# Setup of a conditioned residual block and LSTM: x1 and the first block's input projections made chunk by chunk with the last factor of W2

## The chip, the cores and the metric

One core of one Trainium2 chip runs the whole program. The metric is the device time of one execution in microseconds (us); the kernel before has a median of 2510.31 us over 3 runs. The profiler records one execution apart from these.

## The reference, cut to what matters

```python
# conditioned low-rank block: x (8, 512, 512), ada_emb (8, 512), RANK = 8
c = (ada_emb - mu) / jnp.sqrt(var + LN_EPS) * ln_gamma + ln_beta
h = gelu(c @ W1 + bias1)
w = h @ W2 + bias2                                # W2 (512, 16384)
a1, b1, a2, b2 = [t.reshape(B, D, R) for t in jnp.split(w, 4, axis=-1)]
u = einsum('btd,bdr->btr', x, a2)
mid = gelu(x @ base_down + einsum('btr,blr->btl', u, b2))
v = einsum('blr,btl->btr', b1, mid)
out = mid @ base_up.T + einsum('bkr,btr->btk', a1, v)
x1 = x + (x + out)                                # 2 x + out
# LSTM over T = 512 steps, then a residual
xW = x1 @ Wx + b                                  # b added per gate
for t in range(T):
    a = xW[:, t] + prev_h @ Wh                    # gates i, f, o, g
    next_c = f * prev_c + i * g
    next_h = o * tanh(next_c)
return x1 + hs
```

W2 has four factors. For x1, only `a1` is needed after `v`; everything that the LSTM takes from a token passes through x1 and `Wx`.

## The kernel before, in words

**Setup.** W2 is 32 MB in float32 and does not fit in SBUF. SyncE loads it in 16 chunks of 2 MB (`load_w2`, L259), four for each factor, into four buffers `w2_sb0` to `w2_sb3` (w_sb in the profile, as the trailing digits and the 2 are left out of names). The order of factors is 2 (a2), 3 (b2), 0 (a1), 1 (b1), the rounds r = 0 to 3. A buffer is loaded again when TensorE has counted `ada_mm[dc]` for it. `ada_products` (L399) multiplies one chunk: 16 matmuls of the program, 32 in the profile, since a float32 matmul shows as two. Its products land in `ps_ada`; VectorE turns them with a stream transpose (`ada_turn`, L654) and adds bias2 (`ada_store`, L660), and `ada_taken[dc]` counts the chunks stored.

Where a factor is needed by rows, `turn_rows` (L430) turns its four chunks on TensorE and VectorE copies the bank (L761 for b2, L768 for a1).

**First block of 16 tokens.** Between the rounds TensorE makes the first block's `u`, `mid` and, in `ps_rec1`, the part of x1 that needs only `mid` and base_up (L564 to L567). After round 3 come `v` (L573 to L576), the four low-rank matmuls that end x1 (L578, L579), a transpose of the next block of x (`flip_x(1)`, L581), and then eight projection pieces `wx0` to `wx7` (`prep`, L584), each 32 program matmuls. `by_columns` (L438) is the helper: four matmuls, one for each group of 32 columns, which run side by side. The pieces alternate between the two banks `ps_prep0` and `ps_prep1`; VectorE adds the gate bias and writes `xw[0]` (L690), and a bank is used again when `prep_taken` says so. Chunk c of x1 is rows 128c to 128c + 127 of its 512 features; a projection sums over the four chunks.

**Recurrence.** 512 steps (`step`, L540, on TensorE). Each has 96 bfloat16 matmuls with Wh, in three parts, into `ps_rec0` and `ps_rec1` (L523); VectorE turns and sums them with `xw` (L696, L701), ScalarE and VectorE make gates, cell and state (L708 to L727), and the new state releases the next step's matmuls. While that chain runs TensorE does the same preparation for the block of tokens 16 steps ahead, in 16 slots (`prep`, L460). `prep_taken` counts 16 units taken in each block.

**What sets the order.** Each engine runs its own list in the order written; semaphores alone tie them. There is no planner. Names: `pool_region` holds W1 and later x1 of two blocks, x and `mid`, each transposed; `ps_mid` is `ps_y`; `ps_flip` is `ps_ada1`; the gates read `ps_ada0` and tanh of the cell is written to `ps_turn`.

Of the kernel before, what the change touches and what calls it, by code (L numbers as in the profile page):

```python
# [28 lines left out]
P = 128  # L29
# [39 lines left out]
def cond_residual_lstm(nc, x, cond, base_up, base_down, ln_gamma, ln_beta, w1, bias1, w2, bias2,  # L69
# [14 lines left out]
    with ExitStack() as ctx:  # L84
# [82 lines left out]
        first_banks = ps_rec  # L167

# [20 lines left out]
        wx_doubled, bias_doubled = sem("wx_doubled"), sem("bias_doubled")  # L189

# [47 lines left out]
        def _(sp):  # L238
# [58 lines left out]
        def _(act):  # L297
# [54 lines left out]

            turn_x(1)
# [22 lines left out]
        def _(pe):  # L376
# [68 lines left out]
            def low_rank_matmul(i, bank, weights, rhs, rank_weights, rank_rhs, rank_taken, together=False):  # L445
# [130 lines left out]
            last.then_inc(prep_mm, V_SLOT - MID_SLOT)  # L576
            pe.wait_ge(rows_ready, 2)
            for l in range(KC):  # L578
                last = low_rank_matmul(l * (KC + 1) + KC, *x1_args)  # L579
            last.then_inc(prep_mm, X1_SLOT - V_SLOT)  # L580
            flip_x(1, ps_flip)  # L581
# [11 lines left out]
        def _(dve):  # L593
# [221 lines left out]
```

## Time and profile before

| | |
|---|---|
| median of 3 runs | 2510.31 us |
| the three runs | 2506.6, 2510.31, 2512.61 us |
| the profiled execution, own time | 2508.11 us |
| its span, first to last instruction | 2506.3 us |
| TensorE, busy | 2350.2 us, 94% |
| VectorE, busy | 1868.9 us, 75% |
| ScalarE, busy | 499.9 us, 20% |
| GpSimd, busy | 36.7 us, 1% |
| mean granted TensorE clock | 0.987 of full |
| HBM read, written | 53.67 MB, 8.39 MB |

The span is cut into 40 slices on the page, of some 63 us each. The setup takes a little over two of them, and the DMA engines are at 9 tenths in those two only. A time inside the span is given from its start. Shares of busy time are means over the setup and the 512 steps, which have different limits, so a change in the setup is read from the stretch around its place.

### The profile page before, as it was taken

What the parts mean: (1) busy time and instruction counts of PE and PEld (TensorE: products, weight loads), DVE (VectorE), ACT (ScalarE), POOL (GpSimd) and SP (SyncE); (2) the same over time, 40 slices, a digit from 0 to 9 for tenths busy, and PEclk for the clock granted to TensorE, in tenths of its full rate; (3) what the DMA queues carried; (4) which work ended last, traced back from release to release, by engine and by line L of the source; (5) the groups of instructions that cost most, each with busy time, mean ns of one, the idle gap of its engine ahead of it and who ended that gap; (6) DMA issues with size and microseconds to landing.
All of it is one profiled execution on the core that took longest, in us unless ns stands there. A gap on an engine that the chain in (4) does not pass through costs nothing.

```text
span 2506.3 us, 168661 instructions
## 1 busy us (share of the span) xinstructions
PE 2350.2 (94%) x78753; PEld 2089.3 (83%) x78753; DVE 1868.9 (75%) x8102; ACT 499.9 (20%) x2178; POOL 36.7 (1%) x20
## 2 busy tenths in 40 slices
PE   4699999999999999999999999999999999999997
PEld 2388888888888888888888888888888888888886
DVE  3167777777778777777777777777777777777776
ACT  2211211212121122121121221212211111222111
POOL 3200000000000000000000000000000000000000
PEclk8799999999999999999999999999999999999999
DMA  9900000000000000000000000000000000000000
GB/s 378 356 9 13 13 5 12 13 13 13 13 11 7 13 13 13 13 13 9 8 13 13 13 13 13 7 11 13 13 13 13 11 7 13 13 13 13 9 8 7
DMA packets 30629, 72.88 MB, mean 29 GB/s; under 512 B 10756, under 2 KB 10976, under 8 KB 28904
## 3 DMA queue, kind: packets, MB, share of 16 engines
q1 hardware_dynamic: 25176, 51.18, 6.1%
q8 instruction: 615, 10.08, 1.7%
q10 hardware_dynamic: 4496, 10.65, 1.1%
q14 instruction: 86, 0.70, 0.1%
q0 software_dynamic: 256, 0.26, 0.0%
HBM read 53.67 MB, written 8.39 MB: 25 GB/s over the span
## 4 chain that ended last, share of the span: by engine, by line
PE 74%; DVE 20%; DMA 2%; issue 2%; POOL 1%; ACT 1%; ACTq 0%; DVEq 0%
PE ps_rec L523 57%; PE ps_prep L442 8%; PE ps_y L442 7%; DVE xw L696 6%; DVE ps_ada L701 4%; DVE w_sb L708 3%; DVE h_sb L723 2%; DVE gates L713 2%; DMA xw<-in_L_cond_Wh_dram 2%; DVE h_sb L718 1%; DVE h_sb L727 1%; PE ps_ada L442 1%; DMA w_sb<-in_L_cond_W_dram 1%; PE ps_ada L504 1%; POOL xw L290 0%
## 5 line engine op out<-in xcount | busy, mean ns | idle before, releaser
L523 PE MATMUL ps_rec<-wh_parts,h_sb 128*32 128x256 bf16 x49152 | 1449.8, 273 | 91.9 <-DVE h_sb L727 85.7
L523 PEld LDWEIGHTS ps_rec<-wh_parts,h_sb 128*32 128x32 bf16 x49152 | 1225.2, 97 | 301.0 <-DVE h_sb L727 218.3
L696 DVE STREAM_TRANSPOSE xw<-ps_rec 128x256 f32<-128x256 f32 x1024 | 469.2, 458 | 304.2 <-PE ps_rec L523 275.6
L442 PE MATMUL ps_prep<-pool_region,wx_sb 128*32 128x128 f32 x16384 | 502.4, 273 | 1.0 <-issue 0.7
L358 ACT ACTIVATE gates<-ps_ada 128x64 f32<-128x64 f32 x1024 | 229.2, 224 | 1369.0 <-DVE ps_ada L701 1350.7
L442 PEld LDWEIGHTS ps_prep<-pool_region,wx_sb 128*32 128x32 f32 x16384 | 453.4, 110 | 5.2 <-issue 3.6
L701 DVE TENSOR_REDUCE ps_ada<-xw 128x64 f32<-128x256 f32 x1024 | 435.2, 425 | 17.6
L361 ACT ACTIVATE ps_turn<-gates 128x16 f32<-128x16 f32 x1024 | 191.8, 187 | 531.3 <-DVE gates L713 531.3
L718 DVE SCALAR_TENSOR_TENSOR h_sb<-gates,ps_turn 128x16 f32<-128x16 f32 x1024 | 188.6, 184 | 129.5 <-ACT ps_turn L361 129.5
L723 DVE TENSOR_TENSOR h_sb<-h_sb 128x16 f32<-128x16 f32 x1024 | 199.6, 195 | 35.5
L727 DVE TENSOR_TENSOR h_sb<-h_sb 128x16 f32<-128x16 f32 x1024 | 192.2, 188 | 17.4
L713 DVE SCALAR_TENSOR_TENSOR gates<-w_sb 128x16 f32<-128x16 f32 x1024 | 179.2, 175 | 17.6
L708 DVE SCALAR_TENSOR_TENSOR w_sb<-gates 128x32 f32<-128x32 f32 x1024 | 175.0, 171 | 0.0
L690 DVE TENSOR_TENSOR xw<-ps_prep,vecs_t 128x256 f32<-128x256 f32 x256 | 154.9, 605 | 10.9 <-PE ps_prep L442 10.9
L442 PE MATMUL ps_y<-pool_region,down_sb 128*32 128x128 f32 x4096 | 145.3, 273 | 1.7 <-issue 1.7
L442 PE MATMUL ps_y<-pool_region,up_t 128*32 128x128 f32 x3968 | 137.4, 273 | 0.0
L442 PEld LDWEIGHTS ps_y<-pool_region,down_sb 128*32 128x32 f32 x4096 | 114.3, 110 | 2.1 <-issue 1.9
L442 PEld LDWEIGHTS ps_y<-pool_region,up_t 128*32 128x32 f32 x3968 | 111.8, 110 | 0.8 <-issue 0.5
L746 DVE SCALAR_TENSOR_TENSOR w_sb<-h_sb,pool_region 128x32 f32<-128x32 f32 x512 | 104.2, 203 | 0.0
L408 PE MATMUL ps_ada<-w_sb,hid_t 128*32 128x256 f32 x512 | 46.8, 534 | 37.3 <-DMA w_sb<-in_L_cond_W_dram 35.1
L657 DVE STREAM_TRANSPOSE ada_raw<-ps_ada 128x256 f32<-128x256 f32 x16 | 7.2, 450 | 86.6 <-PE ps_ada L408 86.6
L408 PEld LDWEIGHTS ps_ada<-w_sb,hid_t 128*32 128x32 f32 x512 | 19.5, 146 | 62.2 <-DMA w_sb<-in_L_cond_W_dram 42.1
(90 smaller groups left out, 608.8 us busy)
## 6 DMA issues: line engine op xcount, KB each, us to landing
w_sb<-in_L_cond_W_dram SPq DMA_DIRECT2D x16, 2048.0 KB, 23.2
out_dram<-w_sb SPq DMA_DIRECT2D x256, 32.0 KB, 2.3
x_sb<-in_x_dram SPq DMA_DIRECT2D x248, 32.0 KB, 2.5
xw<-in_L_cond_Wh_dram ACTq DMA_DIRECT2D x4, 1024.0 KB, 13.4
wx_sb<-in_L_cond_Wx_dram ACTq DMA_DIRECT2D x4, 1024.0 KB, 12.4
pool_region<-in_L_cond_W_dram SPq DMA_DIRECT2D x1, 1024.0 KB, 6.4
wx_sb<-in_L_cond_base_up_dram ACTq DMA_DIRECT2D x1, 1024.0 KB, 27.1
down_sb<-in_L_cond_base_down_dram ACTq DMA_DIRECT2D x1, 1024.0 KB, 22.7
```

The costliest lines, as they stand in the source:

```text
L358: nc.scalar.activation(gates[nh][:, 0:GATES * HG], inputs[nh], ACT.Tanh, scale=0.5).then_inc(gates_done[nh], 1)
L361: nc.scalar.activation(tanh_c[nh], gates[nh][:, GATES * HG:], ACT.Tanh, scale=0.5).then_inc(tanh_c_done[nh], 1)
L442: last = nc_mm(dst[cols], weights[:, cols], rhs, start=start, stop=stop, tile_position=(0, GROUP * g))
L523: last = nc_mm(ps_rec[nh][GROUP * j:GROUP * j + GROUP, 0:GATES * HU], h_bits[:, c, :, 1], rhs[:, :, u0:u0 + HU], start=(first and w == 0), ...
L690: last = tt(dst, src, bias, ALU.add)
L696: nc.vector.transpose(xw[par][:, nh, :, :, s:s + LEAD], ps_rec[nh][:, 0:GATES * HU]).then_inc(turn_done[nh], 1)
L701: nc.vector.tensor_reduce(inputs[nh].rearrange("p (k b) -> p k b", b=B), xw[par][:, nh, :, :, s + 1:s + 1 + LEAD], AX.X, ALU.add).then_inc ...
L708: stt(prods[nh], g[:, 0:2 * HG], 1.0, g[:, 3 * HG:5 * HG], ALU.add, ALU.mult).then_inc(prods_done[nh], 1)
L713: stt(gates[nh][:, 4 * HG:], prods[nh][:, HG:], 0.5, prods[nh][:, 0:HG], ALU.mult, ALU.add).then_inc(c_done[nh], 1)
L718: stt(h2[nh], by_chunk(gates[nh][:, 2 * HG:3 * HG]), 1.0, by_chunk(tanh_c[nh]), ALU.add, ALU.mult).then_inc(h_full[nh], 1)
L723: tt(rest1[nh], h2[nh], h2_hi[nh], ALU.subtract).then_inc(h_rest[nh], 1)
L727: tt(rest2[nh], rest1[nh], rest1_hi[nh], ALU.subtract).then_inc(h_ready[nh], 1)
```

## The change

Six things, all in the setup except the last:

1. The load order of the last two factors is swapped: round 2 is now factor 1 (b1), round 3 is factor 0 (a1).
2. `v` is made after the first chunk of round 3 instead of after the fourth. VectorE then writes 2x plus the base_up part as a first x1 (one instruction of 128x512).
3. For each chunk c of a1, `first_x1(c)`: TensorE turns that chunk alone into `ps_prep1`, VectorE copies 64x128 of it, TensorE does the four low-rank matmuls of chunk c, and VectorE adds them to x1 chunk c (128x128).
4. `first_wx(c)`: the part of all eight projection pieces that needs x1 chunk c, 64 program matmuls, into four banks `ps_rec0`, `ps_prep0`, `ps_y`, `ps_turn`, two pieces in each. The banks stay open over the four chunks.
5. VectorE takes banks 0 and 2 with four instructions of 128x256; ScalarE takes banks 1 and 3 with eight of 128x128. `flip_x(1)` moves behind the last projections, and the recurrence waits for `rec_clear` (bank 0 taken).
6. In each later block, the first `u` matmul also waits for `prep_taken` to reach the block's start.

```diff
-            for q in range(2):
+            for r, q in ((2, 1), (3, 0)):
                 for dc in range(KC):
-                    sp.wait_ge(ada_mm[dc], q + 2)
+                    sp.wait_ge(ada_mm[dc], r)
                     load_w2(dc, q)
...
+            def first_projections(i):
+
+                act.wait_ge(prep_mm, V_SLOT + 2 + i)
+                for piece in (2 * i, 2 * i + 1):
+                    nh, g = divmod(piece, GATES)
+                    for c in range(HC):
+                        col = (piece % 2 * HC + c) * TOK
+                        nc.scalar.activation(xw[0][:, nh, g * HC + c, :, LEAD:].rearrange("p b t -> p t b"),
+                                             first_wx_banks[i][:, col:col + TOK].rearrange("p (t b) -> p t b", b=B),
+                                             ACT.Identity, bias=gate_bias[:, nh, g, c:c + 1]).then_inc(prep_taken, 1)
...
+            for i in (1, 3):
+                first_projections(i)
             turn_x(1)
...
                             pe.wait_ge(x_turned, m16 // BT + 1)
+                            if m16:
+                                pe.wait_ge(prep_taken, m16)
...
             ada_matrix(2)
             ada_products(3, 0)
-            turn_rows(0, ps_prep[1], 3)
-            for dc in range(1, KC):
-                ada_products(3, dc)
...
+            def first_x1(c):
+
+                pe.wait_ge(ada_taken[c], 4)
+                turn(ps_prep[1][0:BR, c * P:c * P + P], ada[:, 0, c, :], ident[:]).then_inc(rows_turned, 1)
+                pe.wait_ge(rows_ready, c + 2)
+                by_columns(first_banks[1][:, c * TOK:c * TOK + TOK], a1_t[:, c * P:c * P + P], v_m, start=True,
+                           stop=True).then_inc(x1_mm, 1)
...
+                for i, bank in enumerate(first_wx_banks):
+                    for k in range(2 * HC):
+                        nh, g = divmod(2 * i + k // HC, GATES)
+                        col = g * D + (HC * nh + k % HC) * P
+                        last = by_columns(bank[:, k * TOK:k * TOK + TOK], wx_sb[:, c, col:col + P], x1_t[0][:, c],
+                                          start=(c == 0 and k == 0), stop=(c == KC - 1 and k == 2 * HC - 1))
...
+            first_x1(0)
+            ada_products(3, 1)
+            first_wx(0)
+            first_x1(1)
+            ada_products(3, 2)
+            first_wx(1)
+            first_x1(2)
+            ada_products(3, 3)
+            first_wx(2)
+            first_x1(3)
+            first_wx(3)
+            flip_x(1, ps_flip)
+            pe.wait_ge(rec_clear, 1)
...
+            dve.wait_ge(prep_taken, TAKEN["x1"] + 8 + 3)
+            nc.vector.memset(stat[:, 0:1], 0.0).then_inc(prep_taken, BT - TAKEN["x1"] - 8 - 3)
```

TensorE's list around round 3, before. L408 is a chunk's products, L435 the turn of a1, L575 `v`, and the first L442 ends x1.

```order
L435 MATMUL ps_prep<-ident,ada 64x128 x3
L408 MATMUL ps_ada<-w_sb,hid_t 32x256 [waits ada_turned3,w2_loaded1]
L408 MATMUL ps_ada<-w_sb,hid_t 32x256 x15
L408 MATMUL ps_ada<-w_sb,hid_t 32x256 [waits ada_turned0,w2_loaded2]
L408 MATMUL ps_ada<-w_sb,hid_t 32x256 x15
L408 MATMUL ps_ada<-w_sb,hid_t 32x256 [waits ada_turned1,w2_loaded3]
L408 MATMUL ps_ada<-w_sb,hid_t 32x256 x15
L575 MATMUL ps_rec<-pool_region,ada 64x128 [waits ada_taken0]
```

The same list now, from `v` (L591) to the products of the chunk after next. Line numbers are those of the changed file: L425 is the products, L597 the turn of one chunk, L459 is `by_columns`.

```order
L591 MATMUL ps_rec<-pool_region,ada 64x128 [waits ada_taken3]
L597 MATMUL ps_prep<-ident,ada 64x128 [waits x1_done,prep_taken,ada_taken0,wx_doubled,wx_loaded]
L459 MATMUL ps_rec<-v_m,a_t 32x128 [waits rows_ready]
L459 MATMUL ps_rec<-v_m,a_t 32x128 x3
L425 MATMUL ps_ada<-w_sb,hid_t 32x256 [waits ada_turned3,w2_loaded1]
L425 MATMUL ps_ada<-w_sb,hid_t 32x256 x15
L459 MATMUL ps_rec<-pool_region,wx_sb 32x128 [waits x1_done]
L459 MATMUL ps_rec<-pool_region,wx_sb 32x128 x15
L459 MATMUL ps_prep<-pool_region,wx_sb 32x128 x16
L459 MATMUL ps_y<-pool_region,wx_sb 32x128 x16
L459 MATMUL ps_turn<-pool_region,wx_sb 32x128 x16
L597 MATMUL ps_prep<-ident,ada 64x128 [waits ada_taken1]
```

A quarter of the projections now stands between the products of one chunk and the turn of that chunk, and each turn waits for VectorE twice before the next products.

VectorE's list from the last bias add of round 3 to the first step, before:

```order
L665 TENSOR_TENSOR ada<-ada_raw,bias_sb 128x64 [waits ada_turned3]
L679 TENSOR_TENSOR v_m<-ps_rec,mask 64x128 [waits prep_mm,wh_scaled]
L682 SCALAR_TENSOR_TENSOR pool_region<-pool_region,ps_rec 128x512 [waits x_turned,prep_mm]
L690 TENSOR_TENSOR xw<-ps_prep,vecs_t 128x2x16x8 [waits prep_mm] x8
L696 STREAM_TRANSPOSE xw<-ps_rec 128x64x4 [waits rec_mm0,prep_taken]
```

and now, where L713 is that bias add, L822 the copy of one chunk of a1, L825 the add to x1, and L835 takes two banks:

```order
L713 TENSOR_TENSOR ada<-ada_raw,bias_sb 128x64 [waits ada_turned3]
L822 COPY a_t<-ps_prep 64x128 [waits rows_turned]
L825 TENSOR_TENSOR pool_region<-pool_region,ps_rec 128x128 [waits x1_done,x1_mm]
L835 TENSOR_TENSOR xw<-ps_rec,vecs_t 128x2x16x8 [waits prep_mm,wh_split,wh_scaled]
L835 TENSOR_TENSOR xw<-ps_rec,vecs_t 128x2x16x8
L835 TENSOR_TENSOR xw<-ps_y,vecs_t 128x2x16x8 [waits prep_mm]
L835 TENSOR_TENSOR xw<-ps_y,vecs_t 128x2x16x8
L845 MEMSET stat 8x1 [waits prep_taken]
L744 STREAM_TRANSPOSE xw<-ps_rec 128x64x4 [waits rec_mm0,prep_taken]
```

Four of the eight adds into `xw` have left VectorE's list, and a wait for ScalarE's share (at L845) stands ahead of the first step.

## Rows read from the trace of the kernel before

**Rows 1.** The page's head and its first section, the busy engines.

```profile
span 2506.3 us, 168661 instructions
PE 2350.2 (94%) x78753; PEld 2089.3 (83%) x78753; DVE 1868.9 (75%) x8102; ACT 499.9 (20%) x2178; POOL 36.7 (1%) x20
```

**Rows 2.** Chain that ended last, in order of time: start us, us, what.

```profile
100.86 20.09 DMA w_sb<-in_L_cond_W_dram
120.99 3.33 PE ps_ada L408 x32
...
128.11 14.71 PE ps_prep L442 x509
...
147.77 2.85 PE ps_rec L523 x86
...
152.35 2.85 PE ps_rec L523 x96
```

**Rows 3.** Timeline of TensorE, round 3 to the first step: start, us, instructions [idle before].

```profile
104.49 3.64 PE L408 MATMUL ps_ada<-w_sb,hid_t 128*32 128x256 f32 x32 [3.70 <-DMA w_sb<-in_L_cond_W_dram]
...
109.82 3.64 PE L408 MATMUL ps_ada<-w_sb,hid_t 128*32 128x256 f32 x32 [0.70 <-DMA w_sb<-in_L_cond_W_dram]
115.18 1.93 PE L408 MATMUL ps_ada<-w_sb,hid_t 128*32 128x256 f32 x32 [1.71 <-DMA w_sb<-in_L_cond_W_dram]
120.99 3.33 PE L408 MATMUL ps_ada<-w_sb,hid_t 128*32 128x256 f32 x32 [3.88 <-DMA w_sb<-in_L_cond_W_dram]
124.25 1.34 PE L575 MATMUL ps_rec<-pool_region,ada 128*64 128x128 f32 x8
...
127.15 0.66 PE L495 MATMUL ps_ada<-ident,x_sb 128*128 128x128 f32 x4
...
142.55 0.27 PE L523 MATMUL ps_rec<-wh_parts,h_sb 128*32 128x256 bf16 x1
```

**Rows 4.** Timeline of TensorE, from the turn of b2 to round 2.

```profile
77.10 0.60 PE L435 MATMUL ps_prep<-ident,ada 128*64 128x128 f32 x4 [0.93 <-DVE ada L665]
78.48 1.08 PE L442 MATMUL ps_rec<-pool_region,ada 128*32 128x128 f32 x32 [0.78 <-DVE b_t L761]
...
84.67 1.08 PE L442 MATMUL ps_y<-pool_region,down_sb 128*32 128x128 f32 x32 [1.66 <-issue]
...
87.40 6.49 PE L442 MATMUL ps_rec<-pool_region,up_t 128*32 128x128 f32 x128 [1.43 <-ACT pool_region L316]
93.71 7.08 PE L408 MATMUL ps_ada<-w_sb,hid_t 128*32 128x256 f32 x128
```

**Rows 5.** Timeline of VectorE: a copy at 77.74, and the stretch after the last chunk.

```profile
77.74 0.68 DVE L761 COPY b_t<-ps_prep 64x512 f32<-64x512 f32 x1 [0.78 <-PE ps_prep L435]
...
124.40 0.45 DVE L657 STREAM_TRANSPOSE ada_raw<-ps_ada 128x256 f32<-128x256 f32 x1 [6.52 <-PE ps_ada L408]
124.89 0.22 DVE L665 TENSOR_TENSOR ada<-ada_raw,bias_sb 128x64 f32<-128x64 f32 x1
125.71 0.28 DVE L679 TENSOR_TENSOR v_m<-ps_rec,mask 64x128 f32<-64x128 f32 x1 [0.59 <-PE ps_rec L575]
127.28 0.69 DVE L682 SCALAR_TENSOR_TENSOR pool_region<-pool_region,ps_rec 128x512 f32<-128x512 f32 x1 [1.29 <-PE ps_rec L442]
...
145.15 0.45 DVE L696 STREAM_TRANSPOSE xw<-ps_rec 128x256 f32<-128x256 f32 x1 [1.49 <-PE ps_rec L523]
```

**Rows 6.** Windows: stretch, us, busy of PE, PEld, DVE, ACT, POOL; PEclk, DMA share, GB/s.

```profile
87.40:93.00 5.60, 5.60 (x108) 5.19 (x112) 0.00 (x0) 0.00 (x0) 3.61 (x1) 0.50 1.02 413
...
109.80:113.50 3.70, 3.64 (x32) 1.36 (x32) 0.04 (x1) 0.00 (x0) 0.00 (x0) 0.50 1.01 399
115.20:117.10 1.90, 1.90 (x32) 0.91 (x32) 0.00 (x0) 0.00 (x0) 0.00 (x0) 1.00 1.02 414
...
121.00:123.90 2.90, 2.90 (x28) 1.38 (x32) 0.00 (x0) 0.00 (x0) 0.00 (x0) 0.50 0.00 1
```

**Rows 7.** Groups by line, shapes apart: xcount, busy us, mean ns, idle before.

```profile
L690 DVE TENSOR_TENSOR xw<-ps_prep,vecs_t 128x256 f32<-128x256 f32 x8 | 4.8, 602 | 10.9 <-PE ps_prep L442 10.9
...
L358 ACT ACTIVATE gates<-ps_ada 128x64 f32<-128x64 f32 x1024 | 229.2, 224 | 1369.0 <-DVE ps_ada L701 1350.7
...
L316 ACT ACTIVATE pool_region<-ps_y 128x512 f32<-128x512 f32 x32 | 18.6, 582 | 0.0
```

More of the change, by code:

```diff
@@ L167, in cond_residual_lstm @@
         first_banks = ps_rec
+        first_wx_banks = ps_rec[0], ps_prep[0], ps_y, ps_turn
         cond_loaded, small_loaded, consts_loaded = sem("cond_loaded"), sem("small_loaded"), sem("consts_loaded")
@@ L189, in cond_residual_lstm @@
         wx_doubled, bias_doubled = sem("wx_doubled"), sem("bias_doubled")
+        x1_mm, x1_done, rec_clear = sem("x1_mm"), sem("x1_done"), sem("rec_clear")
         prep_mm, prep_taken = sem("prep_mm"), sem("prep_taken")
@@ L443, in by_columns, with low_rank_matmul @@
                 return last
-            def low_rank_matmul(i, bank, weights, rhs, rank_weights, rank_rhs, rank_taken, together=False):
+            def low_rank_matmul(i, bank, weights, rhs, rank_weights, rank_rhs, rank_taken):
                 l, c = divmod(i, KC + 1)
@@ L453, in low_rank_matmul @@
                 if c < KC:
-                    return by_columns(dst, weights[:, c, cols], rhs[:, c], start=(c == 0 and not (together and l)), stop=False)
+                    return by_columns(dst, weights[:, c, cols], rhs[:, c], start=(c == 0), stop=False)
                 if l == 0:
                     pe.wait_ge(prep_taken, rank_taken)
-                return by_columns(dst, rank_weights[:, cols], rank_rhs, start=False,
-                             stop=(l == KC - 1 or not together))
+                return by_columns(dst, rank_weights[:, cols], rank_rhs, start=False, stop=True)
             def prep(m16, k, par, banks=rank_x1_banks):
@@ L563, in _ @@
             pe.wait_ge(prep_taken, TAKEN["mid"])
-            x1_args = first_banks[1], up_t, mid_t, a1_t, v_m, TAKEN["v"], True
             for l in range(KC):
                 for c in range(KC):
-                    low_rank_matmul(l * (KC + 1) + c, *x1_args)
+                    last = by_columns(first_banks[1][:, l * TOK:l * TOK + TOK], up_t[:, c, l * P:l * P + P], mid_t[:, c],
+                                      start=(c == 0), stop=(c == KC - 1))
+            last.then_inc(x1_mm, 1)
@@ L578, in _ @@
[L578 to L581, printed above, removed]
+            def first_x1(c):
[4 more added lines that the diff above has]
+                           stop=True).then_inc(x1_mm, 1)
@@ new lines, in first_wx @@
+            def first_wx(c):
+                if c < KC - 1:
+                    pe.wait_ge(x1_done, c + 2)
+                else:
+                    pe.wait_ge(prep_taken, TAKEN["x1"])
+                for i, bank in enumerate(first_wx_banks):
[4 more added lines that the diff above has]
+                                          start=(c == 0 and k == 0), stop=(c == KC - 1 and k == 2 * HC - 1))
+                    if c == KC - 1:
+                        last.then_inc(prep_mm, 1 if i < len(first_wx_banks) - 1 else BT - V_SLOT - len(first_wx_banks))
@@ L582, in _ @@
             pe.wait_ge(wx_loaded, 16 * KC)
             pe.wait_ge(wx_doubled, KC)
-            for k in range(X1_SLOT + 1, BT):
-                prep(0, k, 0)
+            pe.wait_ge(prep_taken, TAKEN["v"])
+            pe.wait_ge(x1_done, 1)
+            first_x1(0)
[8 more added lines that the diff above has]
+            first_x1(3)
```

40 lines of the change are left out of this document (30 added, 10 removed).

## The prediction

> **What bounds the kernel now.** I began with the page's head: TensorE is busy for 94% of 2506.3 us [rows 1]. That mean hides the setup, so I went on to the chain of waits in order of time [rows 2]. The reader is to see three stretches in it. Up to 120.99 us the chain rests on a DMA, the last 2 MB chunk of W2. From there to about 142.9 us it is TensorE nearly alone: 3.33 us for the chunk's products, the small steps that end x1, and 14.71 us for the projections. After that the steps follow each other at 152.35 - 147.77 = 4.58 us. The change touches only the middle stretch and TensorE's order before it. Whatever it takes off the start of step 0 comes off the whole, since 512 x 4.58 = 2345 us follow unchanged.
>
> The timeline of TensorE shows where there is room [rows 3]. It waits 3.70, 0.70, 1.71 and 3.88 us for the four chunks of round 3, 10.0 us together. In the windows the granted clock is 0.50 of full (1.2 GHz) at 109.8 to 113.5 and again at 121.0 to 123.9, and 1.00 (2.4 GHz) at 115.2 to 117.1 [rows 6]. The same 32 matmuls take 3.64, 3.33 and 1.93 us there [rows 3]. So on the path 3.33 - 1.93 = 1.4 us are paid for TensorE having stood idle 3.88 us just before.
>
> The Trainium skill, "TensorE: Matmul & The Clock Gate", section "Loop structure matters more than you think", says the same in general: a long DMA wait between bursts of matmuls drops the engine to its low rate, dense work keeps the high one. By that rule the last products cost 1.8 to 1.9 us once projections fill the gaps, and the trace agrees.
>
> **Rates that I use.** Products of a chunk at full clock: 7.08 / 4 = 1.77 us [rows 4]; at half clock 3.42 us to the start of the next thing (8 groups of 0.43), 3.64 to its end [rows 3]. A quarter of the projections is 128 profile matmuls: 14.71 / 4 = 3.68 us at full clock [rows 2]; at half clock 108 of the same shape began in 5.60 us [rows 6], so 128 take 6.6 us. A `by_columns` of 8 profile matmuls passes in 3.68 / 16 = 0.23 us (0.43 until its result is out: the modelled end is some 0.2 later).
>
> **The hand-over of one chunk** (turn, copy, low-rank matmuls) stands nowhere in the trace at this size. The nearest is b2: turn at 77.10, copy 0.68, next matmuls at 78.48, thus 1.38 us [rows 4, 5]. With one turn in place of four (4 take 0.60, one is some 0.27) and a copy of 64x128 in place of 64x512 (0.28 by `v_m` in place of 0.68, [rows 5]) it is 1.38 - 0.33 - 0.40 = 0.65. A turn behind tiled matmuls starts about 0.2 late (my estimate, from 0.66 us for four turns at 127.15, whose own pace is half that [rows 3]). So 0.2 + 0.65 + 0.23 = 1.08 us in which TensorE gets nothing else done. Bounds: 0.8 (no late start) and 1.8 (the b2 row uncut, plus the matmuls).
>
> **The sum, as a timeline of TensorE.** Up to the products of round 3's first chunk nothing changes: the same bytes, the same releases, and they end at 104.49 + 3.64 = 108.1 [rows 3].
> - `v`, 8 matmuls: 1.34 us before, with a wait in it [rows 3]; here at half clock without the wait, between 1.1 and 1.9; I take 1.4 plus 0.15 for the start: 109.65.
> - VectorE then in turn: 0.28 (`v_m`), 0.69 (first x1), 0.45 + 0.22 (turn and bias of chunk 0) with gaps of 0.03 [rows 5]: 111.4. TensorE waits 1.8 us. This is what the change makes late: the first x1 and the chunk's turn stand behind `v` on VectorE.
> - Hand-over of chunk 0, at half clock: 1.3, so 112.7. Chunk 1 landed at 109.8, no wait.
> - Products of chunk 1 at half clock, 3.42: 116.1.
> - Projections 0. When does the clock rise? From the start of dense work the rows have at least 2.9 us (121.0), 3.7 (109.8) and 5.6 (87.4) at half clock [rows 6]. I take 4.3, between them, so 117.0: 0.9 us at half clock do the work of 0.45, and 3.23 follow: 120.25.
> - Chunk 2: 1.08 + 1.77 + 3.68 = 6.53: 126.8. Its data landed at 115.2.
> - Chunk 3: the same 6.53: 133.3. Its data landed at 121.0; the products begin at 127.9, so the DMA is no longer on the path by 6.9 us.
> - Last hand-over: 0.2 + 0.65 + 0.43, then VectorE's add 0.28 with 0.2 around it: 1.76: 135.05.
> - Projections 3: 3.68: 138.75.
> - `flip_x(1)`, which stood beside VectorE's x1 before and is now bare: 0.66 [rows 3]: 139.4.
>
> Step 0 begins at about 139.5 instead of 142.55 [rows 3], which is 3.0 us earlier.
>
> **What else the edits cost.** ScalarE's eight takes of 128x128 have no row; between 0.224 (64 columns) and 0.582 (512) I put 0.28 each [rows 7]. Bank 3 is complete at 139.0, so they end at 140.2, and `prep_taken` is full at 140.4. Before, VectorE's first turn of step 0 came 145.15 - 142.55 = 2.6 us after the step's first matmul [rows 5, 3]; it now comes due at 142.1. The cover is 1.7 us, so the cost is nothing, and stays so up to 0.7 us for each take. Bank 0 is ready after a quarter of projections 3 (136.0) and VectorE needs 2 x 0.60 [rows 7]: `rec_clear` at 137.3, before 139.5. The swap of factors moves the same 8 x 2 MB: nothing. The wait at each block's `u` asks for what VectorE has done before it began that step, and TensorE stands idle there anyway: nothing, 31 times.
>
> **Code loading.** At 84.67 TensorE had been idle 1.66 us with no releaser but "issue", in the midst of dense float32 matmuls while the DMA engines were full [rows 4]. The change puts one more dense stretch (projections 0) under the last loads. The Trainium skill, "Runtime: NRT & Kernel Launch", section "Instruction fetch mechanics", says that each engine fetches blocks of 256 instructions ahead by a DMA queue of its own and that crossing a block is mostly hidden; by it nothing is added. By the row one stall would be, and the gain 1.3 us. The sum takes none, as 128 + 128 matmuls from 87.40 to 100.79 ran on without one [rows 4].
>
> Against the profiled execution's 2508.11 us this gives 2505.1. The median of the runs shown is 2.2 us above that execution, so I predict 2510.3 - 3.0 = **2507.3 us**.
>
> **Rivals.**
> 1. *The DMA stays the bound and everything but the last quarter hides.* Then from 120.99: 1.77 + 3.68 + 1.76 + 3.68 + 0.66 = 11.6, step 0 at 132.6, 9.9 us gained, 2500.4. It speaks for it that the chain now rests on that DMA. Against it: three quarters of the projections (11 us) must fit between 108 and 121, where 10.0 us of waits stood, 3.7 of them before there is anything to do. My timeline is 6.9 us late for chunk 3. Chance 0.04.
> 2. *The clock is up early.* TensorE works from 104.49 to 109.6 without a break, 5.1 us, more than two of the three half-clock stretches above. If it is at 2.4 GHz when chunk 1's products start, 1.65 + 0.45 = 2.1 us come off: 5.1 gained, 2505.2. Against it: 1.8 us of idle follow at once, and before, the work from 104.49 to 109.1 did not raise the clock for 109.8 to 113.5 [rows 6]. Chance 0.17.
> 3. *The hand-overs eat the gain.* Each 0.7 us longer (the upper bound), four times, or two code stalls of 1.66: about 0 gained, 2510. Nothing in the rows excludes it. Chance 0.2.
> 4. *The clock stays down: slower.* The hand-overs of 1.08 us cut the dense work in pieces. If TensorE stays at 1.2 GHz until chunk 3's products are done, the price is 2.5 (projections 0) + 1.65 + 2.9 + 1.65 = 8.7 us: 5.7 slower, 2516.0. It decides from the point where the clock is still 0.50 at projections 1; if it rises after chunk 2's products, 4.15 - 3.0 leaves 1.2 us slower, within 0.2%. Against it: at 109.8 one unbroken burst of 3.64 us was enough for 115.2 to run at 1.00 despite 1.71 us of idle, and products 1 with projections 0 are over 7 us unbroken. Chance 0.04.
> 5. *The change does not do what it says.* Its order stands in TensorE's list, so only its waits could undo it; I include that in rival 3.
>
> **How the numbers follow.** My own forecast has 0.55. About 0.2% (5 us) is what a measurement of this kernel can tell from no change; the three runs alone spread over 6 us. A gain of 3.0 lies inside. Faster by over 5 us: rivals 1 and most of 2, with the noise of two medians: 0.24. Slower by over 5: rival 4 and some noise: 0.05. The rest, 0.71, is the same. Range: down to rival 2 and 1.7 us of noise, 2503.5; up to rival 3 with 1.5 us, 2511.5. With rivals 1 and 4 outside, it leaves out about 2 in 10.
>
> **What would show each step.** Step 0's first matmul at 139.5 (138 to 141.5). TensorE without a wait for the DMA after 109.8. Products of chunks 2 and 3 in 1.8 to 1.95 us, of chunk 1 in 3.4 to 3.7. Hand-overs of 1.1 us for chunks 1 and 2. Clock at 1.00 from about 117. VectorE's first turn of step 0 with TensorE as its releaser, not ScalarE. Steps at 4.58 us. I am wrong if step 0 starts after 142.6 (then a hand-over or the clock is longer), if it starts before 136, or if the steps' period moves.

## The result

The changed kernel has a median of 2499.91 us over 14 runs (2495.41 to 2505.13), the kernel before 2506.45 us over 14 runs (2504.45 to 2512.61). The ratio is 0.9971, 95% interval 0.9962 to 0.9979: 7.3 us faster, between 5.3 and 9.5. I had forecast 2507.3 us, 3.0 us faster, with a range from 2503.5 to 2511.5. The measured time lies below the range, and the gain is over the 0.2% that I had given a chance of 0.24.

The head of the profile after, with its first section:

```profile
span 2502.7 us, 168705 instructions
PE 2344.1 (94%) x78753; PEld 2088.1 (83%) x78753; DVE 1873.9 (75%) x8106; ACT 502.2 (20%) x2186; POOL 36.7 (1%) x20
```

Its own execution took 2504.54 us, near the slow end of the 14. So this profile shows 3.6 us less than the one before [rows 1], not 7.3. TensorE's timeline in it (start us, us, instructions, idle before and who ended it) shows why:

```profile
92.22 2.61 PE L459 MATMUL ps_rec<-pool_region,up_t 128*32 128x128 f32 x88 [0.73 <-ACT pool_region L318]
96.28 1.30 PE L459 MATMUL ps_rec<-pool_region,up_t 128*32 128x128 f32 x40 [1.45 <-issue]
97.40 7.09 PE L425 MATMUL ps_ada<-w_sb,hid_t 128*32 128x256 f32 x128
107.85 3.08 PE L425 MATMUL ps_ada<-w_sb,hid_t 128*32 128x256 f32 x32 [3.36 <-DMA w_sb<-in_L_cond_W_dram]
110.86 1.58 PE L591 MATMUL ps_rec<-pool_region,ada 128*64 128x128 f32 x8
114.12 0.27 PE L597 MATMUL ps_prep<-ident,ada 128*64 128x128 f32 x1 [1.68 <-DVE ada L713]
114.77 0.43 PE L459 MATMUL ps_rec<-v_m,a_t 128*32 128x128 f32 x8 [0.38 <-DVE a_t L822]
115.01 3.35 PE L425 MATMUL ps_ada<-w_sb,hid_t 128*32 128x256 f32 x32
118.11 1.36 PE L459 MATMUL ps_rec<-pool_region,wx_sb 128*32 128x128 f32 x32
...
122.03 0.30 PE L597 MATMUL ps_prep<-ident,ada 128*64 128x128 f32 x1
122.70 0.43 PE L459 MATMUL ps_rec<-v_m,a_t 128*32 128x128 f32 x8 [0.38 <-DVE a_t L822]
122.94 1.91 PE L425 MATMUL ps_ada<-w_sb,hid_t 128*32 128x256 f32 x32
...
128.28 0.30 PE L597 MATMUL ps_prep<-ident,ada 128*64 128x128 f32 x1
...
134.53 0.30 PE L597 MATMUL ps_prep<-ident,ada 128*64 128x128 f32 x1
...
136.04 1.08 PE L459 MATMUL ps_rec<-pool_region,wx_sb 128*32 128x128 f32 x32 [0.41 <-DVE pool_region L825]
...
139.67 0.66 PE L513 MATMUL ps_ada<-ident,x_sb 128*128 128x128 f32 x4
140.25 2.80 PE L541 MATMUL ps_rec<-wh_parts,h_sb 128*32 128x256 bf16 x96
```

Everything ahead of round 3, which the change does not touch, is late in this execution: the products of the round's first chunk begin at 107.85 us where they began at 104.49 [rows 3]. From there on I measure **D**, from that start to step 0's first matmul. D was 142.55 - 104.49 = 38.06 us and is 140.25 - 107.85 = 32.40 us. That is 5.66 us off the stretch which the change rewrites. The waits for W2 within it are gone: before, chunks 1 to 3 were waited for 0.70, 1.71 and 3.88 us [rows 3], and no row behind 107.85 has a DMA as its releaser.

VectorE's timeline after, around the hand-over of chunk 0 and at step 0:

```profile
112.47 0.28 DVE L727 TENSOR_TENSOR v_m<-ps_rec,mask 64x128 f32<-64x128 f32 x1 [7.21 <-PE ps_rec L591]
112.68 0.67 DVE L816 SCALAR_TENSOR_TENSOR pool_region<-pool_region,ps_rec 128x512 f32<-128x512 f32 x1
113.28 0.43 DVE L705 STREAM_TRANSPOSE ada_raw<-ps_ada 128x256 f32<-128x256 f32 x1
113.75 0.23 DVE L713 TENSOR_TENSOR ada<-ada_raw,bias_sb 128x64 f32<-128x64 f32 x1
...
141.12 0.06 DVE L845 MEMSET stat<- 8x1 f32 x1 [1.14 <-ACT xw L362]
142.20 0.45 DVE L744 STREAM_TRANSPOSE xw<-ps_rec 128x256 f32<-128x256 f32 x1 [1.02 <-PE ps_rec L541]
```

The first turn of step 0 comes 142.20 - 140.25 = 1.95 us after the step's first matmul, where it came 2.60 us after it [rows 3, 5]. That is another 0.65 us, so this part of the setup is 6.3 us shorter in all. The last step starts at 2488.68, which is 2346.5 us behind that turn; before it was 2492.69 - 145.15 = 2347.5. Over all profiles of this study that distance lies between 2345.4 and 2348.7 us and goes with no version, so the steps give and take nothing that can be attributed to the change.

Windows of the profile after (stretch, us, busy of PE, PEld, DVE, ACT, POOL; PEclk, DMA share, GB/s):

```profile
108.80:112.00 3.20, 3.20 (x26) 1.80 (x19) 0.00 (x0) 0.00 (x0) 0.00 (x0) 0.52 1.03 415
112.10:115.30 3.20, 1.14 (x21) 0.65 (x22) 1.79 (x6) 0.00 (x0) 0.00 (x0) 1.00 1.02 410
115.60:118.60 3.00, 3.00 (x40) 1.74 (x36) 0.19 (x1) 0.00 (x0) 0.00 (x0) 0.50 1.02 408
118.80:140.00 21.20, 19.66 (x598) 16.66 (x591) 5.43 (x16) 1.44 (x5) 0.00 (x0) 1.00 0.20 70
```

The granted clock falls twice to its lower level, after the wait ahead of chunk 0 and again after the pause of the first hand-over. From 118.8 it stays at 2.4 GHz, the last chunk's products included; those ran at 1.2 GHz before [rows 6].

### The profile page after: what moved, and what is told of

It is laid out like the page before. It is cut to its first block, busy times and chain, and to the rows that moved or that the text cites. A ratio compares the mean times of both kernels' runs of the same rounds, so it can differ in the third digit from the quotient of the medians.

```text
span 2502.7 us, 168705 instructions
## 1 busy us (share of the span) xinstructions
PE 2344.1 (94%) x78753; PEld 2088.1 (83%) x78753; DVE 1873.9 (75%) x8106; ACT 502.2 (20%) x2186; POOL 36.7 (1%) x20
## 4 chain that ended last, share of the span: by engine, by line
PE 75%; DVE 20%; DMA 3%; issue 2%; SPq 0%; ACT 0%; DVEq 0%
PE ps_rec L541 57%; PE ps_y L459 7%; PE ps_prep L459 7%; DVE xw L744 6%; DVE ps_ada L749 4%; DMA w_sb<-in_L_cond_W_dram 3%; DVE w_sb L756 3%; DVE h_sb L771 2%; DVE gates L761 2%; DVE h_sb L766 1%; DVE h_sb L775 1%; PE ps_ada L459 1%; PE ps_ada L425 1%; PE ps_ada L522 1%; PE ps_rec L459 0%
## 5 line engine op out<-in xcount | busy, mean ns | idle before, releaser
L459 PE MATMUL ps_prep<-pool_region,wx_sb 128*32 128x128 f32 x16000 | 491.2, 273 | 0.5 <-issue 0.2
L459 PEld LDWEIGHTS ps_prep<-pool_region,wx_sb 128*32 128x32 f32 x16000 | 443.0, 110 | 3.2 <-issue 2.0
L738 DVE TENSOR_TENSOR xw<-ps_prep,vecs_t 128x256 f32<-128x256 f32 x248 | 149.2, 602 | 0.0
L459 PE MATMUL ps_y<-pool_region,down_sb 128*32 128x128 f32 x4096 | 145.8, 274 | 0.0
L459 PE MATMUL ps_y<-pool_region,up_t 128*32 128x128 f32 x3968 | 135.3, 273 | 0.0
L459 PEld LDWEIGHTS ps_y<-pool_region,down_sb 128*32 128x32 f32 x4096 | 114.8, 111 | 0.2
L459 PEld LDWEIGHTS ps_y<-pool_region,up_t 128*32 128x32 f32 x3968 | 109.7, 110 | 0.5
L425 PE MATMUL ps_ada<-w_sb,hid_t 128*32 128x256 f32 x512 | 41.7, 487 | 31.6 <-DMA w_sb<-in_L_cond_W_dram 29.5
L459 PE MATMUL ps_ada<-pool_region,ada 128*32 128x128 f32 x1984 | 65.0, 273 | 0.0
L425 PEld LDWEIGHTS ps_ada<-w_sb,hid_t 128*32 128x32 f32 x512 | 18.9, 135 | 50.8 <-DMA w_sb<-in_L_cond_W_dram 33.6
```

Of the source, the lines that this page charges most:

```text
L459: last = nc_mm(dst[cols], weights[:, cols], rhs, start=start, stop=stop, tile_position=(0, GROUP * g))
L738: last = tt(dst, src, bias, ALU.add)
```

## The experiments

Theory A: the gain is made inside D, where projections fill TensorE's waits for W2. Rivals: B, the order and the small pieces pay (earlier v, x1 by chunks, ScalarE's share); C, the DMA still bounds; and the clock alone. Timing intervals are about 0.2% wide, 5 us, so I read mostly D, from one profile of each kernel. Ratios are to runs of the kernel before that were taken together with that row's kernel, whose medians lay between 2506.45 and 2507.85 us, so the ratios compare better from row to row than the medians do. All have 95% intervals.

| kernel | starts | D | median | ratio |
|---|---|---|---|---|
| before | 104.49 | 38.06 | 2506.45 | 1 |
| before_again | 103.80 | 38.24 | 2505.41 | 0.9996 (0.9985 to 1.0008) |
| before_warm | 103.14 | 36.69 | 2505.26 | 0.9993 (0.9984 to 1.0002) |
| swap_only | 108.63 | 38.31 | 2507.21 | 1.0004 (0.9994 to 1.0015) |
| wx_last | 102.75 | 34.74 | 2504.55 | 0.9989 (0.9981 to 0.9998) |
| after | 107.85 | 32.40 | 2499.91 | 0.9971 (0.9962 to 0.9979) |
| after_again | 102.38 | 32.39 | 2501.72 | 0.9976 (0.9966 to 0.9987) |
| dve_only | 103.85 | 32.40 | 2499.59 | 0.9972 (0.9961 to 0.9983) |
| flip_early | 102.40 | 31.81 | 2500.84 | 0.9975 (0.9966 to 0.9984) |
| half_after | 102.56 | 30.69 | 2500.29 | 0.9975 (0.9965 to 0.9985) |
| half_before | 102.39 | 29.22 | 2500.74 | 0.9970 (0.9959 to 0.9981) |
| v_early | 103.48 | 30.52 | 2498.25 | 0.9974 (0.9959 to 0.9988) |
| split_hand | 107.67 | 29.08 | 2499.05 | 0.9971 (0.9957 to 0.9984) |
| all_three | 108.39 | 28.52 | 2498.33 | 0.9967 (0.9955 to 0.9978) |
| after_calm | 102.94 | 32.36 | 2499.59 | 0.9972 (0.9961 to 0.9982) |
| three_calm | 103.04 | 28.15 | 2497.13 | 0.9964 (0.9950 to 0.9978) |

**The two kernels again** (no edit).

> The changed kernel once more, unaltered, to see how much two profiled executions of it differ. D is the time from TensorE's start on the first chunk of W2's last round to the first matmul of step 0: 38.06 us in the profile before, 32.40 us in the profile after. Theory A (the gain is made inside D, by projections that fill the waits for W2; what lies ahead of D only varies from execution to execution): D again 32.4 within 1 us, whatever the start of D, which was 104.49 before and 107.85 after; ratio 0.997. Theory B (the change also moves what lies ahead of D): D starts again 3 us later than before.

> The kernel before once more, unaltered, for a second profile. D again 38.06 within 1 us, its start anywhere from 101 to 110 us; ratio 1.000.

D repeats within 0.2 us for both; its start does not. After_again starts round 3 at 102.38, earlier than either profile of before. So theory A's second part holds: what lies ahead of D varies from execution to execution, and the change does not move it.

**wx_last**, the projections not spread:

```diff
-            first_wx(0)
             first_x1(1)
...
-            first_wx(2)
             first_x1(3)
-            first_wx(3)
+            for c in range(KC):
+                first_wx(c)
```

> The changed kernel with all four quarters of the projections behind the last hand-over; v, x1 by chunks, the four banks and ScalarE's share stay. Theory A (filled waits): D = 16.5 (last chunk) + 3.3 + 0.7 + 1.8 (last hand-over with its add) + 14.7 + 0.6 = 37.6 us, and the time is about 5 us above the changed kernel's, nearly the one before. Theory B (earlier v, x1 in pieces and the split of the takes are what pays): D stays at 32.4 to 34 and the time at the changed kernel's.

D was 34.74, between the two theories, and the time 3 to 5 us above the changed kernel's (2504.55 against 2501.72 and 2499.91). So neither was right alone: with nothing filled 3.3 of the 5.66 us remain, and filling brings 2.3. TensorE's timeline from the last chunk on shows what my 37.6 had wrong:

```profile
119.14 1.93 PE L425 MATMUL ps_ada<-w_sb,hid_t 128*32 128x256 f32 x32 [0.16 <-DMA w_sb<-in_L_cond_W_dram]
121.90 0.30 PE L597 MATMUL ps_prep<-ident,ada 128*64 128x128 f32 x1 [0.83 <-DVE ada L711]
122.58 0.43 PE L459 MATMUL ps_rec<-v_m,a_t 128*32 128x128 f32 x8 [0.38 <-DVE a_t L820]
122.82 1.06 PE L459 MATMUL ps_rec<-pool_region,wx_sb 128*32 128x128 f32 x32
...
137.49 2.80 PE L541 MATMUL ps_rec<-wh_parts,h_sb 128*32 128x256 bf16 x96
```

The wait for the last chunk is only 0.16 us, as the hand-overs now stand in the gaps, and the products take 1.93 us instead of 3.33, the pace of the higher clock. Between their end and the first projection lie 122.82 - 121.07 = 1.75 us. Before they were 128.11 - 124.32 = 3.8 us: v, its masking, all of x1's low-rank matmuls and the add of 128x512 [rows 2, 3, 5]. That is 1.4 + 2.05 us. Of the 2.9 us by which my 37.6 was too long, 1.4 are these products, 0.75 the tail (1.75 for 2.5, since the projections of chunk 0 do not wait for the last add), and 0.6 the projections with the transpose (14.67 for 15.3).

**swap_only**, the order of the factors without the chunks:

```diff
-            for q in range(2):
+            for r, q in ((2, 1), (3, 0)):
...
-            turn_rows(0, ps_prep[1], 3)
             for dc in range(1, KC):
                 ada_products(3, dc)
+            turn_rows(0, ps_prep[1], 4)
```

(v stands ahead of the loop over chunks 1 to 3.)

> The kernel before with the two last factors of W2 swapped and v behind the first chunk's products, but a1 turned whole after the last chunk, x1 in one piece and the eight projection pieces behind it as before. D (first chunk's products to step 0's first matmul) was 38.06 and 38.24 us before, 34.74 with x1 by chunks and the projections last. Theory (x1 by chunks is needed for the order to pay): after the last chunk come 3.33 + 0.75 + 0.6 + 0.1 + 0.68 + 0.1 + 1.08 + 0.9 + 14.44 us, D = 38.4 us (37.0 if the clock stays up), time as before. Rival (the swap with v out of the tail is what paid 2 us of the 3.4): D = 36.

D was 38.31, and the ratio 1.0004. The rival falls: moving v out of the tail alone pays nothing, since the whole turn of a1 takes its place. TensorE's timeline:

```profile
124.57 2.55 PE L408 MATMUL ps_ada<-w_sb,hid_t 128*32 128x256 f32 x32 [2.09 <-DMA w_sb<-in_L_cond_W_dram]
128.02 1.03 PE L435 MATMUL ps_prep<-ident,ada 128*64 128x128 f32 x4 [0.90 <-DVE ada L665]
129.82 1.94 PE L442 MATMUL ps_rec<-v_m,a_t 128*32 128x128 f32 x32 [0.78 <-DVE a_t L770]
131.69 1.07 PE L495 MATMUL ps_ada<-ident,x_sb 128*128 128x128 f32 x4
132.73 14.39 PE L442 MATMUL ps_prep<-pool_region,wx_sb 128*32 128x128 f32 x512
```

The reader sees 132.73 - 127.12 = 5.6 us from the last products to the first projection. It is the chunks that make the order pay.

**before_warm**, the clock by itself: matmuls of the identity in the waits.

```diff
+            fill(12)
             ada_products(3, 0)
             turn_rows(0, ps_prep[1], 3)
-            for dc in range(1, KC):
+            for dc, n in ((1, 8), (2, 11), (3, 12)):
+                fill(n)
                 ada_products(3, dc)
```

> The kernel before with matmuls of the identity into an idle PSUM bank while TensorE waits for the chunks of the last round (12, 8, 11 and 12 of them), to keep its clock up; nothing else moves. Clock share of the gain: the last products then take 1.8 to 1.95 us in place of 3.33, v stays at 1.3, D = 36.6 in place of 38.06, time 1.4 us lower. If the clock were most of the gain, D would come near 33.

All four products took 1.93 us and D was 36.69, as expected: the clock alone is worth 1.4 to 1.5 us. The ratio's interval reaches past 1, so the timing by itself does not show it.

**half_after and half_before**, the DMA by itself. Chunks 1 to 3 of the last round load half of their columns (the projections' input is not the reference's).

```diff
-                sp.dma_start(w2_sb[dc][:], w2_view[:, :, bass.ds(q * (D * R) + dc * COLS, COLS)]).then_inc(w2_loaded[dc], 16)
+                cols = COLS // 2 if q == 0 and dc else COLS
+                sp.dma_start(w2_sb[dc][:, :, 0:cols],
+                             w2_view[:, :, bass.ds(q * (D * R) + dc * COLS, cols)]).then_inc(w2_loaded[dc], 16)
```

(`q == 1` in half_before, whose last round is b1.)

> The changed kernel, but chunks 1 to 3 of W2's last round are loaded by half of their columns (the other half keeps the round before), so that they land some 2.7, 5.4 and 8.2 us sooner. Theory A (TensorE is the bound after chunk 0): D unchanged, 32.4 within 0.7 us, and the time as the changed kernel's. Theory C (the DMA still bounds): D falls by 3 to 5 us, and so does the time.

> The kernel before with the same halved loads in its last round (b1). By its profile the DMA ends the wait for each chunk, so TensorE finishes chunk 3 at 12 us after the start of D at 2.4 GHz or 13.5 at 1.2 GHz, where it was 19.8: D = 30.3 to 31.9 us in place of 38.06, and the time 6 to 8 us lower, as low as the changed kernel's or lower. If D falls by less than 4 us, the DMA was not what bounded the kernel before.

In half_before D fell by 8.8 us, a little more than expected, and the time by 6 to 7.5: the DMA bounded D before. In half_after D fell by 1.7 us, more than theory A's 0.7, and four rows tell where:

```profile
102.56 1.93 PE L427 MATMUL ps_ada<-w_sb,hid_t 128*32 128x256 f32 x32 [2.43 <-DMA w_sb<-in_L_cond_W_dram]
104.42 1.09 PE L593 MATMUL ps_rec<-pool_region,ada 128*64 128x128 f32 x8
107.19 0.27 PE L599 MATMUL ps_prep<-ident,ada 128*64 128x128 f32 x1 [1.68 <-DVE ada L715]
...
133.25 2.81 PE L543 MATMUL ps_rec<-wh_parts,h_sb 128*32 128x256 bf16 x96
```

From the first turn to step 0 it is 26.06 us, against 140.25 - 114.12 = 26.13 after. The 1.7 us lie ahead of that turn, in chunk 0's products (1.93 instead of 3.08) and v (1.09 instead of 1.58), which ran at the pace of the higher clock; chunk 0 was loaded whole. Half the bytes behind chunk 0 change nothing: TensorE bounds D now, and theory C falls. It also says that the clock alone can move D by 1.6 us from one execution to another, so a smaller difference between two profiles is not by itself the edit's.

**dve_only**, ScalarE's share taken away:

```diff
-            for i in (1, 3):
-                first_projections(i)
             turn_x(1)
...
-            for i in (0, 2):
+            for i in range(4):
                 first_projections(i)
```

(The count that VectorE waits for behind them is set to match.)

> The changed kernel with all four banks taken by VectorE, ScalarE takes none. VectorE then has eight adds of 0.6 us or less: from 137.3 in the after profile's time they end near 142.3 to 142.6, where its first turn of step 0 came at 142.20. Theory (the takes lie beside step 0's matmuls): D unchanged at 32.4, the first turn of step 0 later by 0 to 0.5 us, time as the changed kernel's. Rival (ScalarE's share is part of the gain): 2 us or more slower than the changed kernel.

D is 32.40 again and the first turn of step 0 comes 1.94 us after its first matmul. ScalarE's share and its 8 takes are free, and give nothing either: VectorE's eight adds ended at 136.99, 1.2 us before that turn at 138.19.

**Three improvements.** v_early puts v ahead of chunk 0's products; flip_early puts `flip_x(1)` ahead of `first_wx(3)`; split_hand puts the turn of a chunk in the midst of the projections ahead of it:

```diff
-            first_wx(0)
-            first_x1(1)
+            first_wx(0, (0, 1))
+            turn_a1(1)
+            first_wx(0, (2, 3))
+            rank_x1(1)
             ada_products(3, 2)
...
+            first_wx(2, (0,))
+            turn_a1(3)
+            first_wx(2, (1,))
+            rank_x1(3)
+            first_wx(2, (2, 3))
```

(`turn_a1` and `rank_x1` are the two halves of `first_x1`.)

> The changed kernel with v ahead of the first chunk's products instead of behind them, so that v, its masking and the first x1 on VectorE fall into the wait for that chunk, in which TensorE was idle 3.36 us. In the after profile v took 1.58 us and VectorE 0.28 + 0.60 us before it could turn chunk 0. Expected: D shorter by 1.6 + 0.9 = 2.5 us less what no longer overlaps, thus 30.0 to 30.5 us, and the time 2 us lower than the changed kernel's. If the hand-over of chunk 0 is not on the path, D stays at 32.4.

> The changed kernel with the transpose of the next x (0.66 us, 0.58 until step 0) moved ahead of the last quarter of the projections, where TensorE waits 0.41 us for VectorE's add. Expected: D = 32.0 in place of 32.40, a difference too small for the timing. If the takes by ScalarE and VectorE set the start of the recurrence, D stays 32.4.

> The changed kernel with each hand-over taken apart: the turn of chunk c stands in the middle of the projections of chunk c - 1, its low-rank matmuls behind them, and for the last chunk two banks of projections follow so that VectorE's add is covered too. In the profiles after, a middle hand-over costs 0.91 us and the last 1.51. Expected, if it is the waits for VectorE (0.38 us each and 0.41) that cost and not the switch of shapes: 0.4 less for two, 0.8 to 1.0 less for the last, D = 30.6 to 30.8 us, time 1.7 us lower than the changed kernel's. If the switches cost, D stays above 31.5.

v_early: D 30.52, the number that I expected, but by other terms too. TensorE's timeline:

```profile
100.09 1.33 PE L590 MATMUL ps_rec<-pool_region,ada 128*64 128x128 f32 x8
103.48 3.55 PE L425 MATMUL ps_ada<-w_sb,hid_t 128*32 128x256 f32 x32 [2.06 <-DMA w_sb<-in_L_cond_W_dram]
107.94 0.27 PE L597 MATMUL ps_prep<-ident,ada 128*64 128x128 f32 x1 [0.90 <-DVE ada L713]
...
120.80 0.31 PE L459 MATMUL ps_y<-pool_region,wx_sb 128*32 128x128 f32 x4 [1.20 <-issue]
```

The wait for VectorE ahead of the first turn is 0.90 us instead of 1.68, and v stands in the DMA's wait: the turn comes 4.46 us into D instead of 6.27. Chunk 1's products ran at the higher clock (1.91 us instead of 3.35), which with projections 0 gave another 1.7 us that I had not forecast, and an idle time of 1.20 us for which the profile shows no releaser took most of that back. flip_early: 31.81, 0.6 less. split_hand: 29.08, better than its 30.6 to 30.8, because chunk 1's products ran at 2.4 GHz in that execution (1.91 us against 3.35); with them at 1.2 GHz it would be 30.5, by my estimate. Its last hand-over, by TensorE's timeline:

```profile
129.47 0.30 PE L596 MATMUL ps_prep<-ident,ada 128*64 128x128 f32 x1
129.70 1.08 PE L459 MATMUL ps_prep<-pool_region,wx_sb 128*32 128x128 f32 x32
130.59 0.40 PE L459 MATMUL ps_rec<-v_m,a_t 128*32 128x128 f32 x8
130.81 1.06 PE L459 MATMUL ps_y<-pool_region,wx_sb 128*32 128x128 f32 x32
```

No row has an idle time in it: the waits for VectorE were the cost, not the change of shapes. In time none of the three differs from the changed kernel by more than the intervals.

**all_three**, these together.

> v ahead of the first chunk, the split hand-overs, and the transpose of x ahead of the last quarter, together. v_early had D = 30.52 with a code stall of 1.20 us in it (29.3 without). Expected D = 29.3 - 1.7 = 27.6 us, between 26.6 (the chunks' landings at 5.3, 10.7 and 16.5 us after the first then bind again) and 28.8 (a stall); time 4 to 5 us below the changed kernel's, ratio to before 0.9955. If what is saved only moves the wait to the DMA, D stays at 29 or more and TensorE shows DMA waits ahead of chunks 2 and 3.

D was 28.52, with idle times of 0.32 and 0.55 us without a releaser in it, and no DMA wait behind chunk 0. But the time, 2498.33 us, is only 1.6 us below the changed kernel's, and the intervals overlap. In its profile D began late, as in the one after. In those two, in swap_only and in split_hand a meeting of two engines stands ahead of it. All engines of the profile after, around b2's last bias add:

```profile
78.15 4.05 POOL L295 TENSOR_TENSOR wh_parts<-xw,wh_parts 128x2048 bf16<-128x2048 f32 x1 [2.01 <-ACT wh_parts L334]
78.53 3.76 DVE L713 TENSOR_TENSOR ada<-ada_raw,bias_sb 128x64 f32<-128x64 f32 x1
```

and the same place in after_again, where VectorE came first:

```profile
76.77 0.22 DVE L713 TENSOR_TENSOR ada<-ada_raw,bias_sb 128x64 f32<-128x64 f32 x1
...
77.91 4.08 POOL L295 TENSOR_TENSOR wh_parts<-xw,wh_parts 128x2048 bf16<-128x2048 f32 x1 [2.01 <-ACT wh_parts L334]
```

The same add takes 3.76 or 0.22 us, and in the first case ends with GpSimd's subtraction (82.29 and 82.20).

What makes VectorE late is TensorE, whose products it turns. TensorE's timeline, in the profile after:

```profile
74.39 3.57 PE L425 MATMUL ps_ada<-w_sb,hid_t 128*32 128x256 f32 x32 [1.48 <-DMA w_sb<-in_L_cond_W_dram]
82.43 1.03 PE L452 MATMUL ps_prep<-ident,ada 128*64 128x128 f32 x4 [4.47 <-DVE ada L713]
```

and in after_again:

```profile
74.28 1.93 PE L425 MATMUL ps_ada<-w_sb,hid_t 128*32 128x256 f32 x32 [1.48 <-DMA w_sb<-in_L_cond_W_dram]
```

Behind the same wait b2's last products ran at a granted clock of 0.52 in the one (74.5 to 77.9) and 1.00 in the other (74.4 to 76.1), so they ended 1.8 us later and the add met the subtraction. The delay then stays: b2's turn begins at 82.43 instead of 77.14, round 2's products at 97.40 instead of 92.31, and D at 107.85 instead of 102.38. In all four late profiles those products took 3.50 to 3.64 us, round 2 began at 97.2 to 98.2 and D at 107.7 to 108.6; in the twelve others they were done by 77.1, round 2 began at 92.0 to 93.7 and D at 102.4 to 104.5.

**after_calm and three_calm** make GpSimd wait there:

```diff
+                if k == KC - 1:
+                    pool.wait_ge(ada_taken[KC - 1], 2)
```

> The changed kernel, but GpSimd waits with its last subtraction (the last part of Wh) until VectorE has stored the last chunk of b2. In four profiles (after, swap_only, split_hand, all_three) that subtraction began at 77.8 to 78.5 us just ahead of VectorE's bias add, and the add of 64 columns took 3.27 to 4.08 us in place of 0.22, until GpSimd was done; D then began at 107.7 to 108.6. In the seven other full profiles it did not, and D began at 102.4 to 104.5. Theory (the executions' spread is in part this meeting of VectorE and GpSimd): no add over 0.3 us at that place, D begins at 102 to 105, D again 32.4, median 0.5 to 2 us below the changed kernel's. Rival (the late start has another cause, the loads): D still begins at 107 or later in one execution of three.

> The same wait in the kernel with v early, the split hand-overs and the early transpose. D 27.5 to 28.8, beginning at 102 to 105, so step 0 starts at 130 to 133 us where it was 142.55 before and 140.25 after. If the profiles are a fair sample of the timed executions, the median is 2495 to 2497 us and the ratio to before 0.9950 to 0.9960; a ratio at the changed kernel's 0.9975 would say that the 3.9 us by which D is shorter are lost again in the steps.

In both the add took 0.23 us, D began at 102.94 and 103.04 and was 32.36 and 28.15 us. But in both b2's last products took 1.93 or 1.94 us and VectorE had finished 1.2 and 0.6 us before GpSimd's subtraction began, so the wait had nothing to hold back. That it removes the late start is therefore not shown; after_calm's median, 2499.59, is the changed kernel's. Three_calm's 2497.13 us (2496.32 to 2498.2, 5 runs) is the lowest median of the study, 2.8 us below the changed kernel's, though its ratio, 0.9964, misses the forecast 0.9950 to 0.9960 and its interval takes in the changed kernel's ratio.

## Why the prediction was wrong

**The bound and the overlap were right; the terms and the base were not.** D's end is set by TensorE, not by the DMA; rival 1 (9.9 us) did not happen, and chunk 3's products began 129.19 - 107.85 = 21.3 us into D, 4.8 us behind their landing before at 16.5. The takes, `rec_clear`, the swap and the waits in later blocks cost nothing; dve_only shows the first. Rival 4 did not happen. The steps kept 4.58 us. Rival 3 did not either: the hand-overs were shorter, not longer. Rival 2, the clock up by chunk 1's products, did not happen in either profile of the changed kernel (3.35 and 2.96 us), but in v_early, split_hand, all_three and three_calm (1.91 us).

**One sign was met by luck.** Step 0's first matmul stood at 140.25, inside the 138 to 141.5 that I had given, because a start 3.4 us late hid most of a D 5.66 us shorter. In after_again it stood at 134.77, before the 136 that I had named as a sign of being wrong.

**The terms of the sum were too large; this is the step that failed.** I had step 0 at 139.5 with a start at 104.49, D = 35.0 us; it was 32.4 in both profiles, and two terms make most of the 2.6 us.
- The hand-overs: 1.3 + 2 x 1.08 + 1.76 = 5.2 us forecast; measured 115.01 - 114.12 = 0.89, 122.94 - 122.03 = 0.91 twice, and 136.04 - 134.53 = 1.51, together 4.2. I had added 0.2 us to each for a late turn behind tiled matmuls, an estimate from four turns in a row; the turn began at 122.03 where the projections ahead of it ended at 122.10.
- The clock: I took chunk 0's and chunk 1's products and a part of projections 0 at 1.2 GHz as the profile before had them. The first took 3.01 us to the next matmul instead of 3.6, the second 3.10 instead of 3.42, projections 0 took 3.92 instead of 4.15: 1.2 us. In seven other profiles of kernels with the same list there, chunk 0's products took 1.93 to 3.60 us, so one profile is a draw from a spread for such a term.
- The rest, 0.35 us, is the pace behind: products and projections of a chunk pass in 5.34 us, not 5.45, and the transpose in 0.58.

**Step 0 itself.** I kept the 2.6 us from its first matmul to VectorE's first turn; they became 1.95. TensorE's timeline before shows an idle time without a releaser in the midst of that step:

```profile
144.09 1.93 PE L523 MATMUL ps_rec<-wh_parts,h_sb 128*32 128x256 bf16 x63 [0.29 <-issue]
```

The step's first 33 matmuls, with the last three projections among them, had taken from 142.55 to 144.09. In half_before and swap_only, with the old order of projections and no such idle time, the turn came 2.19 and 2.03 us behind the first matmul. So at most 0.25 of the 0.65 us is what those two also lack, and the rest goes with that idle time, which stands in both profiles before; its cause is not shown.

**The base.** 3.9 of the 7.4 us by which I missed are not in the sum at all; the other 3.5 are the two terms and step 0. I set the forecast against the median of three runs, 2510.31 us, though the profiled execution stood at 2508.11; over 14 runs the median is 2506.45. The runs of both kernels spread over 8 to 10 us, and I had allowed 1.7 for that.

**Two rules.** The Trainium skill, "TensorE: Matmul & The Clock Gate", section "Loop structure matters more than you think", says that matmuls go to the low rate behind a long wait for a DMA and keep the high one when they are dense. Where the waits were filled the trace agrees, products 2 and 3 took 1.91 us, and before_warm puts the worth of that here at 1.4 to 1.5 us. Single bursts differ, though: behind waits of 2.43 us (half_after) and 2.06 us (v_early) the products took 1.93 and 3.55 us.

The Trainium skill, "Runtime: NRT & Kernel Launch", section "Instruction fetch mechanics", says that crossing from one block of instructions to the next is mostly hidden. The trace after agrees: no idle time of TensorE without a releaser lay in D. But one of 1.20 us lay in v_early's and 0.32 and 0.55 us in all_three's. Whether these are the loading of code, no run tested.

**What stays open:** why b2's last products get the lower clock in some executions behind the same wait, and how much of the runs' spread that is. The four late profiles were taken of executions near the slow end of their kernels' runs (2504.54 of at most 2505.13 us after, 2511.99 of 2512.01, 2502.2 of 2504.9, 2501.64 of 2501.78), which speaks for it but does not measure it. Between all_three and the changed kernel, 3.9 us of D did not show in the medians beyond doubt.

## What to carry to other kernels

Where an engine waits for the pieces of a load, the sum of its waits is not the room: of 10.0 us here, filling brought 2.3, getting the dependent small steps out from behind the last piece brought about as much again (2.05), and the higher clock of the last products 1.4. Work that depends on a load should be cut as the load is cut, or a change of order pays nothing (swap_only). And for a change of a few us in a long kernel, measure the rewritten stretch between two of its own marks; the whole time, with 5 to 14 runs of each kernel, could not tell most of these versions apart.

## What the runs showed of the hardware

An add of 64 columns on VectorE, both inputs in SBUF, took 3.27 to 4.08 us instead of 0.22 where GpSimd had begun a subtraction of 2048 columns less than 0.9 us before (after, swap_only, split_hand, all_three), and 0.82 us in v_early, where that was nearly done. It ended when the subtraction ended (82.29 and 82.20 in the profile after, 77.70 and 77.62 in v_early). Instructions of VectorE with an input in PSUM showed nothing of the kind while GpSimd worked: in after_again a transpose took 0.45 us at 72.87 and a multiplication with the mask 0.28 us at 80.10. That difference was not tested by a run of its own.
